# Cross-attention kernel on one core: queries in two batches, and the split of the attention output placed later

## The diff under test

The queries of sequence 0 are made as before. Those of sequences 1 to 4 are made together in attention 0, and those of 5 to 7 in attention 3, by products with 448 and 336 columns, one for each of four blocks of 128 outputs (`query_product`). For this the latents are loaded once more, side by side, into `lq`, and split into `lq_hi` and `lq_lo`. `lq` and the finished queries lie where w1 lay, so w1's load moves from attention 0 into attention 5 (13 of its 16 slices) and behind the last scores (the other 3). ScalarE makes the high part of the attention output after the first group's exponentials instead of before them, and VectorE its low part after the first group's four maxima instead of after the first. VectorE makes the low part of a context after the last group's maxima instead of before them.

```diff
+Q_FIRST, Q_COUNT = (1, 5), (4, 3)
+NQ = 1 + 2 * NT
+W1_HELD = 13
...
+        lq_at = TAIL + Q_COUNT[0] * NT * T
+        qa_at = lq_at + Q_COUNT[0] * NT * T
+        lq = view("lq", TAIL, [P, NT, Q_COUNT[0] * T])
+        lq_lo = view("lq_lo", TAIL, [P, NT, Q_COUNT[0] * T], F32R)
+        lq_hi = view("lq_hi", lq_at, [P, NT, Q_COUNT[0] * T], F32R)
+        q_batch = [view("qa", qa_at, [P, NT, Q_COUNT[0] * T]),
+                   view("qb", TAIL + 4 * WORDS - Q_COUNT[1] * NT * T, [P, NT, Q_COUNT[1] * T])]
...
+        def queries(b):
+            if b == 0:
+                return queries0
+            n = 0 if b < Q_FIRST[1] else 1
+            at = (b - Q_FIRST[n]) * T
+            return q_batch[n][:, :, at:at + T]
...
                 if b >= 2:
                     wait(sp, "kv_ready", (b - 1) * NPC)
-                    wait(sp, "qp_ready", b - 1)
+                    wait(sp, "qp_ready", 1)
...
+            def load_query_latents(n):
+                first, count = Q_FIRST[n], Q_COUNT[n]
+                wait(sp, "latc_stored", 16 * (first + count))
+                wait(sp, "qp_ready", 1 + n * NT)
+                for j in range(count):
+                    sp.dma_start(lq[:, :, j * T:(j + 1) * T], latc_scratch[first + j]).then_inc(s["lq_loaded"], 16)
...
             wait(sp, "ffn_ready", B)
+            load_query_latents(0)
             load_mask(1)
             load_latents(0)
             load_context(2)
             store_columns(B - 1)
-            sp.dma_start(w1[:, :, :, :], a["w1"]).then_inc(s["w1_loaded"], 16)
             load_mask(2)
             for b in range(1, B - 1):
                 load_latents(b)
+                if b == 1:
+                    load_query_latents(1)
+                if b == Q_FIRST[1]:
+                    wait(sp, "s_done", Q_FIRST[1] * NT)
+                    sp.dma_start(w1[:, 0:W1_HELD], a["w1"][:, 0:W1_HELD]).then_inc(s["w1_loaded"], 16)
                 if real(b + 2):
                     load_context(b + 2)
                     load_mask(b + 2)
...
+            wait(sp, "s_done", B * NT)
+            sp.dma_start(w1[:, W1_HELD:NF], a["w1"][:, W1_HELD:NF]).then_inc(s["w1_loaded"], 16)
...
+            def query_latents_low(n):
+                w = Q_COUNT[n] * T
+                dve.wait_ge(s["lq_hi_ready"], n + 1)
+                v.tensor_tensor(lq_lo[:, :, 0:w], lq[:, :, 0:w], lq_hi[:, :, 0:w].bitcast(F32), ALU.subtract
+                                ).then_inc(s["lq_ready"], 1)
...
                 if b:
                     attention_output(b - 1)
-                group_max(b, 0, 0, 1)
+                group_max(b, 0)
                 if b:
                     attention_low(b - 1)
-                group_max(b, 0, 1)
                 if b == B - 1:
                     h1_low(0)
                     h1_low(1)
...
                     mask(b + 1)
                 if b:
                     rms_end(b - 1)
+                if b == 0:
+                    query_latents_low(0)
+                if b == 2:
+                    query_latents_low(1)
                 if b == B - 1:
                     w1_low(0, 0, 0)
                 group_max(b, 2)
-                if real(b + 2):
-                    context_low(b + 2)
                 if b == B - 1:
                     w1_low(1, 1, 1)
                 group_max(b, 3)
+                if real(b + 2):
+                    context_low(b + 2)
                 inverse_sums(b)
...
-            def query_columns(b):
-                act.wait_ge(s["qp_ready"], b + 1)
-                columns(queries[b % 2], tiles(7), None, "q_b", "qt_ready")
+            def first_query_columns():
+                act.wait_ge(s["qp_ready"], 1)
+                columns(queries0, tiles(7), None, "q_b", "qt_ready")
+
+            def query_latents_high(n):
+                w = Q_COUNT[n] * T
+                act.wait_ge(s["lq_loaded"], 16 * sum(Q_COUNT[:n + 1]))
+                c_.copy(lq_hi[:, :, 0:w], lq[:, :, 0:w]).then_inc(s["lq_hi_ready"], 1)
+
+            def query_keep(n, m):
+                w = Q_COUNT[n] * T
+                act.wait_ge(s["qp_ready"], 1 + n * NT + m + 1)
+                c_.activation(q_batch[n][:, m, :], bank[7][:, 0:w], ACT.Identity, bias=V["q_b"][:, m:m + 1]
+                              ).then_inc(s["qt_ready"], 1)
...
             def attention(b):
                 more = real(b + 1)
                 full = real(b + 2)
+                batch = {0: 0, 3: 1}.get(b)
+                exps(b, 0)
                 if b:
                     attention_high(b - 1)
-                exps(b, 0)
                 if more:
                     kv_keep(b + 1, 0)
                 else:
...
                 keep_turned(b, 0)
                 if full:
                     kv_keep(b + 1, 1)
+                if b == 0:
+                    query_latents_high(0)
+                if b == 2:
+                    query_latents_high(1)
...
                 exps(b, 2)
                 if more:
                     kv_keep(b + 1, 4 if full else 2)
+                if batch is not None:
+                    query_keep(batch, 0)
                 keep_turned(b, 2)
                 if more:
                     kv_keep(b + 1, 5 if full else 3)
+                if batch is not None:
+                    query_keep(batch, 1)
                 if real(b + 2):
                     context_high(b + 2)
                 if not more:
...
                 exps(b, 3)
                 if more:
                     kv_keep(b + 1, 6 if full else 4)
-                    query_columns(b + 1)
+                if batch is not None:
+                    query_keep(batch, 2)
                 keep_turned(b, 3)
                 if more:
                     kv_keep(b + 1, 7 if full else 5)
+                    if batch is not None:
+                        query_keep(batch, 3)
...
+            act.wait_ge(s["w1_loaded"], 32)
...
-            def query(b):
-                pe.wait_ge(s["cx_ready"], b + 1)
+            def first_query():
+                pe.wait_ge(s["cx_ready"], 1)
                 pe.wait_ge(s["wsplit"], 3)
-                if b == 0:
-                    pe.wait_ge(s["y_ready"], B)
-                wait(pe, "h1_ready", b - 1)
-                x = (cx_hi[b % 2], cx_lo[b % 2])
+                pe.wait_ge(s["y_ready"], B)
+                x = (cx_hi[0], cx_lo[0])
                 for m in range(NT):
                     for k in range(NT):
                         for w, c in in_parts(parts("qw"), x):
...
                                           stop=k == NT - 1 and w is w_lo["qw"])
                 i.then_inc(s["qp_ready"], 1)
 
+            def query_product(n, m):
+                width = Q_COUNT[n] * T
+                if m == 0:
+                    pe.wait_ge(s["lq_ready"], n + 1)
+                    if n:
+                        pe.wait_ge(s["h1_ready"], 3)
+                pe.wait_ge(s["qt_ready"], 1 + n * NT + m)
+                x = (lq_hi, lq_lo)
+                for k in range(NT):
+                    for w, c in in_parts(parts("qw"), x):
+                        i = t_.matmul(bank[7][:, 0:width], w[:, k, m * P:(m + 1) * P], c[:, k, 0:width],
+                                      start=k == 0 and w is w_hi["qw"] and c is lq_hi,
+                                      stop=k == NT - 1 and w is w_lo["qw"])
+                i.then_inc(s["qp_ready"], 1)
+
             def output_projection(b):
                 pe.wait_ge(s["lt_ready"], b + 1)
                 pe.wait_ge(s["wsplit"], 4)
-                if b < B - 1:
-                    pe.wait_ge(s["qt_ready"], b + 2)
+                if b in (0, 3):
+                    pe.wait_ge(s["qt_ready"], 1 + NT if b == 0 else NQ)
...
-                    pe.wait_ge(s["qt_ready"], b + 1)
+                    pe.wait_ge(s["qt_ready"], 1 if b == 0 else 1 + NT if b < Q_FIRST[1] else NQ)
...
                 scores(b, 2)
                 if more:
                     kv(b + 1, 4 if full else 2)
+                    if batch is not None:
+                        query_product(batch, 0)
                 else:
                     pe.wait_ge(s["h1_lo_ready"], 2)
                     hidden_product(0, 0, 0, first=True)
                 probs_turned(b, 2)
                 if more:
                     kv(b + 1, 5 if full else 3)
+                    if batch is not None:
+                        query_product(batch, 1)
                 weighted(b, 2)
                 scores(b, 3)
                 if more:
                     kv(b + 1, 6 if full else 4)
-                    query(b + 1)
+                    if batch is not None:
+                        query_product(batch, 2)
                 else:
                     hidden_product(0, 1, 1, first=True)
                 probs_turned(b, 3)
                 if more:
                     kv(b + 1, 7 if full else 5)
+                    if batch is not None:
+                        query_product(batch, 3)
                 sums_turned(b)
```

(21 more changed lines are left out.)

## The program it belongs to

```python
h = jnp.concatenate([x, latents], axis=1)              # x: (8, 375, 512), latents: (8, 112, 512)
q = (latents @ q_w + q_b).reshape(b, k_len, NH, DH)    # 16 heads of 32
kv = (h @ kv_w + kv_b).reshape(b, p + k_len, NH, DH, 2)
attn = jnp.einsum('bkhd,bnhd->bhkn', q, kmat) / DH
attn = jnp.where(full_mask[:, None, None, :], attn, -jnp.inf)
attn = jax.nn.softmax(attn, axis=-1)
attn_out = jnp.einsum('bhkn,bnhd->bkhd', attn, v).reshape(b, k_len, H)
attn_out = attn_out @ out_w + out_b + residual
out = rmsnorm(attn_out, postnorm_w)
out = jax.nn.gelu(out @ mlp_w1 + mlp_b1) @ mlp_w2 + mlp_b2
return out + residual
```

## The kernel as it stood

| | before |
|---|---|
| median of 3 runs | 940.33 us (940.27 to 940.37) |
| profiled execution, its own time | 939.03 us |
| its span | 937.3 us |
| mean granted TensorE clock | 0.989 |
| TensorE busy | 881.1 us (94%) |
| VectorE busy | 563.5 us (60%) |
| ScalarE busy | 428.5 us (46%) |
| GpSimd busy | 228.5 us (24%) |
| DMA | 78.98 MB, mean 84 GB/s |

### Profiler output for the unedited kernel

How to read it: one execution, slowest core, us unless ns; L and a number is a source line. 1 busy time by engine, 2 the same in 40 slices (tenths; PEclk the granted TensorE clock), 3 DMA queues, 4 the chain that set the end, 5 groups by cost and what they waited for, 6 DMA issues and landing times.

```text
span 937.3 us, 17650 instructions
## 1 busy us (share of the span) xinstructions
PE 881.1 (94%) x6876; PEld 690.0 (74%) x6876; DVE 563.5 (60%) x1308; ACT 428.5 (46%) x981; POOL 228.5 (24%) x242
## 2 busy tenths in 40 slices
PE   6677999999999998999999999999999997999998
PEld 5666768677677765667777777777776766788897
DVE  3498999999999898343323232323233256544754
ACT  3214242433343535327565656565656672433442
POOL 3545546464546395000000000000000002000100
PEclk9988999999999999999999999999999999999999
DMA  7647755472736433007010101010100240000200
GB/s 263 158 111 206 187 148 152 118 187 81 198 89 181 111 98 102 27 1 259 9 53 9 54 8 54 9 53 9 53 9 11 92 156 1 1 0 0 79 0 34
DMA packets 40587, 78.98 MB, mean 84 GB/s; under 512 B 17774, under 2 KB 23918, under 8 KB 38719
## 3 DMA queue, kind: packets, MB, share of 16 engines
q1 hardware_dynamic: 40510, 77.94, 28.9%
HBM read 68.75 MB, written 9.18 MB: 83 GB/s over the span
## 4 chain that ended last, share of the span: by engine, by line
PE 39%; issue 11%; DVE 2%; ACT 2%; DMA 1%; POOL 1%; DVEq 0%; ACTq 0%; POOLq 0%
PE bank L1736 8%; PE bank L1723 7%; PE bank L1613 6%; PE bank L1607 5%; PE bank L1686 3%; PE bank L1628 3%; PE bank L1678 2%; PE bank L1708 2%; PE bank L1642 1%; ACT smb L1221 1%; DMA lat_in<-lat_scratch 1%; DVE rows_y L897 1%; DVE lt_lo L882 1%; PE bank L1696 0%; PE bank L1362 0%
## 5 line engine op out<-in xcount | busy, mean ns | idle before, releaser
L866 DVE CUSTOM_DVE_ANT_0 smb<-bank,mask 112x487 f32<-112x487 f32 x128 | 78.6, 660 | 101.9 <-issue 101.8
L659 DVE TENSOR_TENSOR_SCAN scan<-bank,scan 128x448 f32<-128x448 f32 x128 | 132.0, 1072 | 7.8 <-POOL scan L515 7.8
L1368 PEld LDWEIGHTS bank<-xj,front 128*128 128x128 f32 x1024 | 119.6, 196 | 13.5 <-issue 8.1
L1368 PE MATMUL bank<-xj,front 128*128 128x112 f32 x1024 | 122.1, 280 | 4.9 <-POOL xj L503 4.9
L512 POOL TENSOR_TENSOR scan<-scan,ks 128x896 f32<-128x896 f32 x64 | 124.1, 1938 | 9.1 <-DMA scan<-v_scratch 9.0
L1221 ACT ACTIVATE smb<-smb,nmax 112x487 f32<-112x487 f32 x128 | 88.4, 692 | 77.7 <-DVE nmax L866 77.1
L489 POOL TENSOR_TENSOR small<-small,neghalf 112x1 f32<-112x1 f32 x24 | 13.4, 559 | 399.9 <-DVE small L892 306.8
L666 DVE TENSOR_TENSOR scan<-scan,bank 128x896 f32<-128x896 f32 x64 | 68.8, 1077 | 0.8
L503 POOL TENSOR_TENSOR xj<-tmp,xa 128x448 f32<-128x448 f32 x40 | 42.4, 1062 | 81.9 <-DVE tmp L628 81.9
L1686 PE MATMUL bank<-ident,smb 112*122 112x112 f32 x512 | 59.6, 262 | 2.7 <-ACT smb L1221 1.3
L1686 PEld LDWEIGHTS bank<-ident,smb 112*122 112x122 f32 x512 | 51.3, 138 | 10.8 <-ACT smb L1221 7.6
(11 more groups left out here) (180 smaller groups left out, 1862.0 us busy)
## 6 DMA issues: line engine op xcount, KB each, us to landing
scan<-v_scratch SPq DMA_DIRECT2D x64, 448.0 KB, 5.8
cx<-in_ctxt SPq DMA_DIRECT2D x8, 750.0 KB, 5.0
raw_w<-in_wbig SPq DMA_DIRECT2D x4, 1024.0 KB, 8.7
w<-in_w SPq DMA_DIRECT2D x1, 4096.0 KB, 13.0
w<-in_w SPq DMA_DIRECT2D x2, 2048.0 KB, 7.7
v_scratch<-vt SPq DMA_DIRECT2D x64, 56.0 KB, 1.8
tail<-in_wbig SPq DMA_DIRECT2D x3, 1024.0 KB, 10.7
front<-in_wbig SPq DMA_DIRECT2D x2, 1024.0 KB, 10.4
```

Of the source, the lines that this page charges most:

```text
L659: n = v.tensor_tensor_scan(flat, decay, flat, 0.0, ALU.mult, ALU.add)
L866: v.tensor_tensor_reduce(sm[r], bank[r][0:T, 0:NKEY], mask_b[b % 2][:, :], -1.0 / DH, 3e38, ALU.add, ALU.min, nmax[:, h:h + 1]).then_inc(s ...
L1368: i = t_.matmul(tiles(dst)[:, m, :], w[:, k, m * P:(m + 1) * P], x[:, k, :], start=k == 0, stop=k == NT - 1)
```

## On the chip

New time over old: 0.9836, so faster.

| | before | after |
|---|---|---|
| median | 940.3 us (939.03 to 940.37, 4 runs) | 925.34 us (924.61 to 926.43, 4 runs) |
| profiled execution, its own time | 939.03 us | 925.07 us |
| its span | 937.3 us | 923.3 us |
| mean granted TensorE clock in it | 0.989 | 0.980 |
| TensorE busy | 881.1 us | 865.5 us |

The ratio is 0.9836, with a 95% interval from 0.982 to 0.9852. The kernel got faster by 15 us; 22.9 us were forecast. The prediction's chances for faster, same and slower part at 2%: a gain of 1.6% counts as the same time, to which it gave 0.01.

What follows compares the result with a forecast made beforehand. The prediction took TensorE to set the pace in the attention stage, its chain of waits almost without a gap. From 940.3 us it took 19.9 (queries) and 7 (split) and added 4 (stall): 917.4, predicted as 917.5 us, range 912.5 to 922.5.

Steps and rivals of the forecast that it cites:

- the main term: Attention stage, on TensorE: batching the query products of seven sequences cuts 37.1 us to 17.2 us, saving 19.9 us.
- the stall in attention 5: Attention 5: context 7 queues behind the load of w1, and ScalarE's last exponentials wait; 4 us lost, once.
- The first group should cost what the second does: 1.0 us less in seven attentions.: First head group of seven attentions: moving the output's split back shortens scores to transposes by 1.0 us each, 7 us.
- The projection that needs the split comes one product later, so I expect no new wait there.: Output projection after the first head group: the later split brings no new wait, so no time was set against it.
- Elsewhere the loads cost nothing that shows: Loads of attention 0 and the late sixteenths of w1: they should mostly fit, with no time added for them.
- the strongest way to no gain: Attention 0, attention 5 and the MLP's start: loads stall 30 us together, giving 943 us; chance of slower 0.02.

## Review

### Why the prediction was wrong

The kernel took 925.3 us, the forecast was 917.5 us with a range from 912.5 to 922.5. The direction and the main term were right; two of the smaller steps failed, and the range left no room for them. Between two profiled executions 8.9 us of the forecast gain are missing: 5.65 us lie in attentions 6 and 7, 1.5 us in attention 5 and 2.1 us behind the last scores; the rest came out 0.3 us better than forecast.

**The main cause, as forecast.** The gain comes from the queries of seven sequences. Before, each sequence's 48 matmuls with 112 columns held TensorE for 5.30 us, 37.1 us in all, on a chain that ran through TensorE almost without a gap. After, four products with 448 columns take 2.44 us each and four with 336 columns 1.84 us each, 17.1 us in all; 17.2 were forecast by scaling 2.67 us at 488 columns with the columns. With the output's split back in its old place and the rest of the change as it is, the kernel took 927.2 us, 13.3 us less than the 940.55 of the kernel before, and this with the stall in attention 5 still in it. Attentions 1, 2 and 4, which make no queries of their own any more, fell from 46.8 to 41.5 us in this run, and to 40.5 us with the moved split. No run takes the third part of the change, a context's low part made later, by itself. Four times the columns (112 to 448) cost only 1.84 times the time of twelve matmuls (5.30 / 4 = 1.33 to 2.44 us). The Trainium skill ("TensorE: Matmul & The Clock Gate", Back-to-back issue gap) says that the spacing of matmuls in a stream of weight loads and matmuls is set by both. The spacings here, 110 ns at 112 columns and 203 ns at 448, agree with that, though no run changes the weight loads alone.

**"The first group should cost what the second does: 1.0 us less in seven attentions."** This is what the later split of the attention output was to bring. It held in five: with the split back in its old place the first groups of attentions 1 to 5 took 12.74 to 12.80 us instead of 11.80 to 11.83. Making the split after the exponentials shortens the way from the first scores to their transposes from 5.36 to 4.44 us in attention 1.

**"The projection that needs the split comes one product later, so I expect no new wait there." This step failed.** A piece of keys and values stands between the transposes and the projection only while two more sequences follow. In attentions 6 and 7 the program has no such piece at this place, and the projection comes right behind the transposes. There the split (1.21 us on ScalarE, then 1.07 us on VectorE) is the last to end, and TensorE stood idle for 1.62 us each time; after the wait in attention 7 most of the projection ran at half clock (1.2 GHz; 0.57 granted on average), 4.59 us long instead of 3.0. With the split early again in these two attentions alone, they took 37.4 us instead of 38.3 and, up to the last scores, 25.75 us instead of 28.2. Of the forecast 7 us from the moved split about 1.4 were left: 4.8 us gained in five attentions and 3.4 lost in two. The order of the program in its last two sequences would have shown it.

**The stall in attention 5 was seen, and sized too small.** Forecast were 4 us, since context 7 waits behind 3.3 MB of w1 in the same queue. Measured: the context's rows landed 12.2 us after their issue instead of 5.0, and the latent columns, loaded right behind them, after 13.4 us instead of 5.5. ScalarE waited 5.1 us for the latent columns, TensorE 3.66 us; and behind that idle stretch TensorE ran at half clock (granted 0.50), so that 16 transposes took 3.25 us instead of 1.70. Attention 5 took 45.98 us instead of 40.53, a loss of 5.45 us. The idle time came out close to the 4 us, in part by luck. The prediction put the landing at about 35 us into the attention, but its own terms (issue at 20.5, then 10.6 us for w1 and 4.9 us for the context) add up to 36.0, and it doesn't say how 4 us follow from a landing 5 us late; the last load landed at 35.3. The half clock behind the idle stretch was left out. With context 7 loaded ahead of w1 attention 5 took 40.53 us, and the kernel 919.1 us. The Trainium skill ("DMA: Bandwidth & Descriptors", Queues, rings and completion order) says that descriptors are taken in ring order on each of the DMA engines, which agrees with what both orders of the loads show. Elsewhere the loads cost nothing that shows, as forecast: attention 0 came out 4.49 us longer where 4.5 were forecast, and the idle stretches of TensorE behind the last scores are as long as before (2.26 and 2.86 us). Stalls by loads of 30 us, the strongest way to no gain, were far off.

**Nothing was set aside for the clock.** From the last scores to the end the profile after is 2.1 us longer, with the first and third output products of the MLP in part at half clock (granted 0.66 and 0.68 over their windows). TensorE had been idle for 2.3 and 2.9 us before them, as in the kernel before, whose first profile showed 1.00 in both. Profiled a second time, that kernel also had the first product in part at half clock, 4.59 instead of 3.03 us, but not the third; in the changed kernel with the split early in attentions 6 and 7 alone it was the third (4.61 us) and not the first (3.03 us). The Trainium skill ("TensorE: Matmul & The Clock Gate", What's actually happening) says that the gate watches activity in windows that run freely, independent of the program; equal idle stretches that are followed by either clock fit that. With matmuls put into both idle stretches (the first only shortened, from 2.26 to 1.45 us, and the product behind it 1.1 us later) one profile had the full clock, but the median was no better (917.0 us against 916.4 us without them). What brings the half clock there isn't settled, nor how much of it the change brings.

With both faults mended, the context ahead of w1 and the split early in attentions 6 and 7, the kernel took 916.4 us: the forecast without its 4 us of stall is 913.4, and 2 us more where the split isn't moved in two attentions, 915.4. The median lies 1 us above that, well within its own spread (913.4 to 919.9 us). The sizes of single terms come from one profile of each kernel.

### What to carry to other kernels

Where TensorE holds the chain, batching narrow products was priced well by scaling a wide product of the same kind with its columns (2.45 forecast and 2.44 us measured at 448 columns, 1.84 and 1.84 us at 336). The same rule fails for the narrow products themselves: 0.61 us would come out for twelve matmuls with 112 columns, and they took 1.33 us. Check an edit to a loop in the last iterations by themselves, where the work that hides a dependency may be left out. When a large load moves, look at what is issued right behind it in the same queue and when that is needed; and an idle stretch of TensorE costs more than its length if the clock falls behind it.

### What the runs showed that was not expected

- An idle stretch of 1.62 us in attention 7 was followed by half clock and one of the same length in attention 6 was not; the stretch of 3.66 us in attention 5 was followed by it. Half clock for a part of one operation cost about 1.5 us each time: 3.25 for 1.70 us, 4.59 for 3.0 us.
- Seven executions of the kernel before on one chip took 939.6 to 944.5 us, and its two profiles had mean clocks of 0.989 and 0.985. A difference of 2 us at one place of two single profiles says little about a change.
- The first layer, which the change doesn't touch, varies more than most of the effects looked for: the first scores of attention 0 start at 417.6 to 422.6 us in the eight profiles. Stretches between two starts of scores, like the 40.53 us of attention 5, come out within 0.2 us in the profiles that share them where no load is waited for. Attention 5 with its stall took 45.98, 46.68 and, with the longer first group, 47.43 us. So the lengths of such stretches show differences that the medians can't.
